# Two attention layers on one core: the outlook layer's values, head products and folding in another form

**Profile.** The page is one execution under the profiler, slowest core; times in us unless marked ns, Lnnn a source line. Parts: engine busy times, 40 slices in busy tenths (PEclk is TensorE's granted clock), DMA queues, the critical chain, the costliest instruction groups (busy, mean ns, idle before and its releaser), DMA issues. The chain is left out here.

```text
span 7946.2 us, 193906 instructions
## 1 busy us (share of the span) xinstructions
PE 7674.3 (97%) x74372; PEld 5867.1 (74%) x74372; DVE 5891.0 (74%) x8561; ACT 4120.0 (52%) x8995; POOL 1553.4 (20%) x1298
## 2 busy tenths in 40 slices
PE   7999999999999999999988999999999999999999
PEld 5777777777777777777766787787788778778777
DVE  6878787888878787888866667667767676766675
ACT  4555555555555555555544454445445445545543
POOL 1111111111111111111112222222222222222222
PEclk9999999999999999999998999999999999999999
DMA  1110101011111101011111122112212212221221
GB/s 41 38 48 24 48 24 48 24 48 33 40 46 26 48 24 48 24 48 31 42 36 55 49 70 75 57 56 75 67 47 73 75 53 60 75 66 48 75 70 48
DMA packets 95559, 394.69 MB, mean 50 GB/s; under 512 B 14066, under 2 KB 14962, under 8 KB 88883
## 3 DMA queue, kind: packets, MB, share of 16 engines
q1 hardware_dynamic: 95026, 387.29, 17.4%
HBM read 233.09 MB, written 154.14 MB: 49 GB/s over the span
## 5 line engine op out<-in xcount | busy, mean ns | idle before, releaser
L944 DVE STREAM_TRANSPOSE t<-z 96x2784 f32<-96x2784 f32 x384 | 1168.7, 3062 | 519.1 <-PE l_bank L979 436.4
L979 PE MATMUL l_bank<-t,v 96*32 96x87 f32 x21504 | 1322.6, 366 | 16.1 <-DVE t L944 16.1
L955 PEld LDWEIGHTS l_bank<-wv,xn 96*96 96x96 f32 x14336 | 1235.2, 165 | 88.5 <-ACT v L963 45.1
L955 PE MATMUL l_bank<-wv,xn 96*96 96x96 f32 x14336 | 1271.9, 249 | 29.4 <-ACT v L963 29.4
L979 PEld LDWEIGHTS l_bank<-t,v 96*32 96x32 f32 x21504 | 1132.3, 134 | 183.9 <-issue 35.9
L358 POOL TENSOR_TENSOR prob<-prob,rtotal 128x1176 f32<-128x1176 f32 x256 | 559.1, 2184 | 3568.4 <-DVE rtotal L353 3568.4
L240 PE MATMUL l_bank<-xn,wqkv 96*128 96x392 f32 (+1 forms) x3072 | 1080.0, 498 | 45.4 <-ACT q L251 41.8
L938 ACT ACTIVATE z<-a 32x252 f32<-32x252 f32 (+1 forms) x2304 | 928.6, 403 | 372.9 <-DVE t L944 189.6
L240 PEld LDWEIGHTS l_bank<-xn,wqkv 96*128 96x128 f32 (+1 forms) x3072 | 569.5, 189 | 532.8 <-ACT q L251 61.9
L274 PE MATMUL l_bank<-wqkv,xn 96*128 96x192 f32 (+1 forms) x4096 | 781.7, 332 | 0.0
L988 ACT ACTIVATE o<-l_bank 96x435 f32<-96x435 f32 (+1 forms) x768 | 384.9, 510 | 731.3 <-PE l_bank L979 729.7
(11 more groups left out here) (96 smaller groups left out, 10378.2 us busy)
## 6 DMA issues: line engine op xcount, KB each, us to landing
rows<-x_scratch SPq DMA_DIRECT2D x512, 294.0 KB, 3.6
x<-in_x SPq DMA_DIRECT2D x32, 2352.0 KB, 13.0
x_scratch<-x SPq DMA_DIRECT2D x32, 2352.0 KB, 10.6
out<-rows SPq DMA_DIRECT2D x256, 294.0 KB, 3.0
wqkv<-in_w_qkv SPq DMA_DIRECT2D x1, 436.5 KB
wa<-in_w_a SPq DMA_DIRECT2D x1, 364.5 KB, 3.4
mask_sb<-in_mask SPq DMA_DIRECT2D x1, 196.0 KB
rel_sb<-in_rel SPq DMA_DIRECT2D x1, 147.0 KB
```

The costliest lines, as they stand in the source:

```text
L944: dve.transpose(t[:, hs % TSLOTS, :], z[:, hs % ZSLOTS, :]).then_inc(t_ready, 1)
L955: mm = pe.matmul(VB[kb % 2][0:CH, k * CH:(k + 1) * CH], xn[:, s, kc, f, 2 * row:2 * row + K, :].rearrange("p r x -> p (r x)"), wv[:, kc, c ...
L979: mm = pe.matmul(OB[kb][32 * h:32 * h + 32, k * TC:(k + 1) * TC], v[:, row, HD * h:HD * (h + 1)], turned[:, :, row], start=True, stop=True)
```

**Old kernel.**

| what | before |
|---|---|
| time, median of 3 runs (lowest to highest) | 7948.89 us (7947.73 to 7952.66) |
| the profiled execution: its time, its span | 7947.97 us, 7946.2 us |
| granted TensorE clock, mean | 0.995 |
| TensorE matmuls, busy | 7674.3 us (97%) |
| VectorE, busy | 5891.0 us (74%) |
| ScalarE, busy | 4120.0 us (52%) |
| GpSimd, busy | 1553.4 us (20%) |
| turns on VectorE (L944), 96 x 2784 elements | 384 of 3062 ns |

**Reference program.**

```python
def _L1_conv_ref(x, Wv, Wa, ba, Wp, bp):        # x: 32 x 56 x 56 x 192, group-normed
    v = x @ Wv
    vp = jnp.pad(v, ((0, 0), (PAD, PAD), (PAD, PAD), (0, 0)))
    patches = jnp.stack([vp[:, i:i + STRIDE * h:STRIDE, j:j + STRIDE * w:STRIDE, :] for i in range(K) for j in range(K)], axis=3)
    patches = patches.reshape(Bn, h * w, KK, HEADS, HEAD_DIM)      # h = w = 28, KK = 9, 6 heads of 32
    pooled = x.reshape(Bn, h, STRIDE, w, STRIDE, C).mean(axis=(2, 4))
    a = (pooled.reshape(Bn, h * w, C) @ Wa + ba).reshape(Bn, h * w, HEADS, KK, KK) * SCALE
    a = jax.nn.softmax(a, axis=-1)
    out = jnp.einsum('bnhpq,bnqhd->bnphd', a, patches).reshape(Bn, h, w, KK, C)
    acc = jnp.zeros((Bn, Hn + 2 * PAD, Wn + 2 * PAD, C), x.dtype)
    for idx, (i, j) in enumerate((i, j) for i in range(K) for j in range(K)):
        acc = acc.at[:, i:i + STRIDE * h:STRIDE, j:j + STRIDE * w:STRIDE, :].add(out[:, :, :, idx, :])
    return acc[:, PAD:PAD + Hn, PAD:PAD + Wn, :] @ Wp + bp
x = x + _L0_conv_ref(_gn(x), ...)
x = x + _L1_conv_ref(_gn(x), ...)
```

**Change tried.** The second layer is rebuilt; the first is as it was. Values are made per four image rows of 16 columns (64 places), even heads on output partitions 0 to 63 and odd heads on 64 to 127, and stored as block-diagonal pairs in vbd. A head matmul takes 128 rows (a pair of heads, 64 places each) and up to three place rows as moving columns, and adds overlapping rows into the same PSUM columns (six units u of three banks an image, each with two 64-column tiles). The spread writes three kinds of z, 24 instructions for each unit of a head pair and an image half. ScalarE copies two rows of each place row straight into y and VectorE adds the third; GpSimd mends the seams between column quarters. Pooling moves to GpSimd, the logits' bias into their matmul, and the projection gives 128 output rows in two 64-column tiles.

```diff
-        def act_spread(act, i, hs):
...
-            for p0, p1 in ((0, 2 * K), (2 * K, KK)):
...
-                for qy in range(K):
...
-                    act.activation(diagonal, src, ACT.Copy).then_inc(z_ready if p0 else z_begun, 1)
+        SPREADS = [4, 6, 2]
+        BANDS = [[(0, 1, 0), (0, 2, 1)], [(1, 1, 0), (1, 2, 1), (0, 0, 1)], [(1, 0, 1)]]
+        def spread(act, k, g, hp, par, spair, qy, s2, last, signal):
...
+            p0, p1 = (2 * K, KK) if last else (0, 2 * K)
...
+                               [[first.ap[0][0], 32], [32 * step, p1 - p0], [2 * K * 32 + 2, JQ], [1, K]])
+            act.activation(diagonal, src[:, qy, p0:p1, :, :], ACT.Copy).then_inc(signal, 1)
+        def act_spread(act, i, g, hp, k):
+            unit = 2 * NHP * i + NHP * g + hp
+            act.wait_ge(a_ready, NHP * i + hp + 1)
+            at(act, t_ready, KINDS * (unit - 1) + ORDER.index(k) + 1)
+            for last in range(2):
+                if last:
+                    act.wait_ge(z_begun[k], SPREADS[k] * (unit + 1))
+                signal = z_ready[k] if last else z_begun[k]
+                for par in range(2):
+                    for spair, qy, s2 in BANDS[k]:
+                        spread(act, k, g, hp, par, spair, qy, s2, last, signal)
+        def dve_turn(dve, i, g, hp, k):
...
+            dve.transpose(t[:, hp, REGION[k]:REGION[k] + NCOL * 32].rearrange("p (y x l b) -> p x y b l", y=K, l=32, b=2),
+                          z[:, k, :].rearrange("p (x y b n) -> p x y b n", y=K, b=2, n=32)).then_inc(t_ready, 1)
...
-                for k, row in enumerate(bank_rows[kb]):
                     for kc in range(NC):
-                        mm = pe.matmul(VB[kb % 2][0:CH, k * CH:(k + 1) * CH],
-                                       xn[:, s, kc, f, 2 * row:2 * row + K, :].rearrange("p r x -> p (r x)"),
-                                       wv[:, kc, c * CH:(c + 1) * CH], start=(kc == 0), stop=(kc == NC - 1))
+                        for par in range(2):
+                            mm = pe.matmul(VB[kb % 2][64 * par:64 * par + 64, col:col + CH],
+                                           xn[:, kc, q, 4 * m:4 * m + 4, :].rearrange("p r x -> p (r x)"),
+                                           wv[:, kc, :].rearrange("p (h o d) -> p o h d", h=NHP, o=2)[:, par],
+                                           start=(kc == 0), stop=(kc == NC - 1))
...
+            for par in range(2):
+                rows64 = slice(64 * par, 64 * par + 64)
+                copy = act.activation(vbd[rows64, n0:n1, :, HD * par:HD * (par + 1)],
+                                      VB[kb % 2][rows64, 0:(n1 - n0) * CH]
+                                      .rearrange("p (n h d) -> p n h d", h=NHP, d=HD), ACT.Copy)
...
-                    for h in range(HC):
-                        turned = t[:, (HC * g + h) % TSLOTS, :].rearrange("p (n i) -> p n i", i=IP)
-                        mm = pe.matmul(OB[kb][32 * h:32 * h + 32, k * TC:(k + 1) * TC],
-                                       v[:, row, HD * h:HD * (h + 1)], turned[:, :, row],
-                                       start=True, stop=True)
+        def pe_unit(pe, i, u):
...
+                for n, (m, kind, nk, slot) in enumerate(STEPS[b]):
+                    for tile, (hp, q) in enumerate(UNITS[u]):
+                        lane = kind * NCOL * 32 + 2 * (16 * (q // 2) + m)
+                        first = t[:, hp, lane:lane + 1]
+                        moving = bass.AP(first.tensor, first.offset, [first.ap[0], [64, nk * NCOL // 2], [1, 2]])
+                        mm = pe.matmul(OB[k % 6][64 * tile:64 * tile + 64, slot * NCOL:(slot + nk) * NCOL],
+                                       vbd[:, V_TILES * (q % 2) + NM * (q // 2) + m, hp, :], moving,
+                                       start=(n == 0), stop=True, skip_group_check=True)
...
+        def act_copy(act, i, u, b):
...
+            act.activation(dst_y[:, 20 * b:20 * b + 2 * n, col:col + 16].rearrange("p (h r) x -> p h r x", r=2),
+                           bass.AP(first.tensor, first.offset, [first.ap[0], [NCOL, n], [16, 2], [1, 16]]),
+                           ACT.Copy).then_inc(copied, 1)
...
+        def dve_add(dve, i, u, b):
...
+            dve.tensor_tensor(dst, bass.AP(first.tensor, first.offset, [first.ap[0], [NCOL, n], [1, 16]]),
+                              dst, ALU.add).then_inc(folded, 1)
...
+                for kc in range(3):
+                    for half, (row, part64) in enumerate(tiles):
...
+                        tokens = (slice(0, ROW), slice(0, ROW // 2), slice(ROW // 2, ROW))[kc]
...
+                        mm = pe.matmul(OB[j % 6][64 * half:64 * half + 64, tokens],
+                                       wp_sb[:, kc, 64 * part64:64 * part64 + 64],
...
             def image(i, front, norms):        # ScalarE
+                for n, k in enumerate(ORDER):
+                    act_spread(act, i, 1, 0, k)
+                    act_copy(act, i, 0, n)
+                for b in range(UB):
+                    act_copy(act, i, 1, b)
+                for n, k in enumerate(ORDER):
+                    act_spread(act, i, 1, 1, k)
+                    act_copy(act, i, 2, n)
+                for n, k in enumerate(ORDER):
...
+                        act_values(act, i + 1, 0, 2 * n)
+                    act_spread(act, i, 1, 2, k)
...
+                        act_values(act, i + 1, 0, 2 * n + 1)
...
+                    act_exp(act, i + 1, 0)
+                    act_exp(act, i + 1, 1)
+                for u in (3, 4, 5):
+                    for b in range(UB):
+                        act_copy(act, i, u, b)
...
             def image(i, front, norms):        # TensorE
+                for u in range(3):
+                    pe_unit(pe, i, u)
...
+                    pe_values(pe, i + 1, 0)
                     pe_logits(pe, i + 1)
+                for u in range(3, NU):
+                    pe_unit(pe, i, u)
...
+                    pe_values(pe, i + 1, 1)
                 pe_proj(pe, i)
```

More of the change, by code:

```diff
@@ L682, in outlook_layer @@
         OB, VB = bank[0:6], bank[6:8]
[L683 to L688, removed]
+        NM = HN // 2
+        QS = 4
+        JQ = HALF // 2
+        XQ = 16
+        NHP = HEADS // 2
+        XP, NCOL = 8, 48
+        EVEN_A, ODD, EVEN_B = range(3)
+        KINDS = 3
+        ORDER = [ODD, EVEN_A, EVEN_B]
+        SPREADS = [4, 6, 2]
+        BANDS = [[(0, 1, 0), (0, 2, 1)], [(1, 1, 0), (1, 2, 1), (0, 0, 1)], [(1, 0, 1)]]
@@ L713, in outlook_layer @@
-        o = sb("o1", [CH, HN, TC])
+        NJ = 2 * JQ
+        AHP = NHP * KK * KK
+        UNITS = [((0, 0), (1, 0)), ((0, 2), (1, 2)), ((2, 0), (2, 2)),
+                 ((0, 1), (1, 1)), ((0, 3), (1, 3)), ((2, 1), (2, 3))]
+        NU = len(UNITS)
+        UB = 3
+        STEPS = [[(m, 0, 3, 2 * m) for m in range(4)] + [(4, 0, 2, 8)],
+                 [(4, 2, 1, 0)] + [(m, 0, 3, 2 * (m - 5)) for m in range(5, 9)] + [(9, 0, 2, 8)],
+                 [(9, 2, 1, 0)] + [(m, 0, 3, 2 * (m - 10)) for m in range(10, 13)] + [(13, 0, 2, 6)]]
@@ new lines, in outlook_layer @@
+        COPIES, ADDS = 4, 3
+        YFIX = 12
+        WRAPS = 3
+        PROJ = 12
+        NORMS = 8
+        rb = sb("rb", [128, 2, 3, ROW])
+        wv = sb("wv", [CH, NC, C])
+        wa = sb("wa", [CH + 1, NC, 2 * AHP])
+        wp_sb = sb("wp1", [128, 3, C])
+        bp = sb("bp1", [128, 2])
+        norm = sb("norm1", [CH, 2, B, NC])
+        xn = sb("xn1", [CH, NC, QS, RAS - 1, XQ])
+        y = [sb("y0", [128, RAS, RAS]), sb("y1", [128, RAS, 32])]
+        pooled = sb("pooled", [CH + 1, NC, NJ, 64])
@@ L729, in outlook_layer @@
[L729 to L738, removed]
+        o_raw, copied, folded = sem("o1_raw"), sem("copied"), sem("folded")
+        yfix, y_ready = sem("yfix"), sem("y_ready")
+        proj_raw, res_done = sem("proj1_raw"), sem("res1_done")
@@ L778, in act_norms @@
             act.wait_ge(normed, 10)
[L782 to L814, removed]
+        def norm_piece(n, o, q0, q1, x0, x1_, n0, n1):
+            c, first = n % NC, 2 * WIN * (n // NC) + SHIFT
+            dst = xn[:, c, q0:q1, first:first + 2 * WIN, x0:x1_]
+            v0, v1 = (q0 - 1, q1 - 1) if (o and x0 == 0) else (q0, q1)
+            return dst, rows[:, c, 2 * v0 + o:2 * v1 + o - 1:2, :, n0:n1]
@@ new lines, in dve_norm @@
+        def dve_norm(dve, i, n):
+            wait_norm(dve, i, n)
+            scale, shift = affine(i, n % NC)
+            dst, src = norm_piece(n, 1, 0, QS, 11, XQ, 0, 5)
+            dve.tensor_scalar(dst, src, scale, shift, ALU.mult, ALU.add)
+            dst, src = norm_piece(n, 1, 1, QS, 0, 4, 3, WIN)
+            dve.tensor_scalar(dst, src, scale, shift, ALU.mult, ALU.add)
+            c, first = n % NC, 2 * WIN * (n // NC) + SHIFT
+            dst = xn[:, c, 0, first:first + 2 * WIN, 1:4]
+            dve.tensor_scalar(dst, rows[:, c, NWIN - 1, :, 4:WIN], scale, shift, ALU.mult, ALU.add).then_inc(xn_raw, 1)
@@ L828, in dve_pool @@
```

(240 more changed lines are left out.)

468 lines of the change are left out of this document (189 added, 279 removed).

**Predicted.** ScalarE was to bound each second-layer image: 75 us of work plus some 23 us of waits, a period near 98 us. 7948 - 32 x 18.5 with a little more start-up gave 7360 us, between 7070 and 7680.

**Outcome.** The edit cost 1.3% of the run time.

| what | before | after |
|---|---|---|
| time, median | 7950.77 us (4 runs, 7947.73 to 7954.11) | 8051.75 us (4 runs, 8046.75 to 8057.73) |
| ratio, 95% interval | | 1.0127 [1.011, 1.0145] |
| profiled execution: time, span | 7947.97, 7946.2 us | 8046.75, 8045.0 us |
| granted TensorE clock, mean | 0.995 | 0.914 |

A forecast was written before the change was run, and what follows sets the result against it.

The forecast's parts named there:

- TensorE needs about 70 us an image: Second layer, TensorE's matmuls for one image: values 20 us, heads 21, projection 17, logits 12, at an estimated 0.45 ns a column.
- That makes ScalarE the longest engine: Second layer, ScalarE's work for one image: spreads 43 us, value copies 13, folding copies 9, norms 6, exp 3, together 75 us.
- Some 23 us of ScalarE waits, so a period near 98 us: Second layer's image loop: engines waiting for each other add some 23 us to ScalarE's work, giving a period near 98 us.
- A little more start-up: Small addition, given no size of its own, to the sum 7948 - 32 x 18.5 that gave 7360 us.
- The ring of spread, turn, heads and copy runs nearly serially: Slow case, second layer: over 45 us of waits on ScalarE's 75, period 121 us, about 8100 us; slower given 0.07.

**Why the prediction was wrong.**

It forecast 7360 us, 590 us faster; the kernel took 8051.75 us, 101 us slower.

**"TensorE needs about 70 us an image", after setting the pace before: the direction was right, the size too small.** Its matmul time fell from about 115 to 86 us an image. One part of the difference is the head matmuls: 192 of their records took 12.99 us at a granted clock of 0.95 (the stretch at 5052.14), so an image's 384 take about 26 us, where 21 were forecast. Most of the rest goes with the clock, which was 0.83 in the mean of the loop. These stretches of one image, in columns of us, busy time and records of TensorE, its weight loads, VectorE, ScalarE and GpSimd, then granted clock, DMA share and GB/s, show where it was low:

```profile
5121.40:5131.00 9.60, 9.60 (x134) 9.19 (x136) 5.82 (x15) 7.25 (x27) 4.48 (x6) 0.81 0.24 65
5131.00:5152.00 21.00, 12.72 (x196) 12.24 (x194) 9.34 (x9) 17.09 (x56) 8.74 (x13) 0.68 0.01 2
5152.00:5172.00 20.00, 15.07 (x150) 9.94 (x148) 12.80 (x16) 4.96 (x9) 0.00 (x0) 0.93 0.00 1
```

A clock of 0.68 is a mean of stretches at the two levels, 1.2 and 2.4 GHz. Two stretches of the values, one image earlier, show both:

```profile
5011.24 3.47 PE L970 MATMUL l_bank<-wv,xn 96*64 96x96 f32 x80
5020.81 3.47 PE L970 MATMUL l_bank<-wv,xn 96*64 96x96 f32 x40 [6.09 <-ACT vbd L984]
```

A 96-column record takes 3.47/80 = 43 ns in the first, at a granted clock of 1.00, and 3.47/40 = 87 ns in the second, at 0.50, after 6.09 us of idle time. The Trainium skill, "TensorE: Matmul & The Clock Gate", section "What's actually happening", says that the clock is halved when the engine has been idle. The trace agrees, by the two rows. An image's 448 value records took 25.9 us in all (the five stretches from 5130.79 on); at 43 ns each they would take 19.4.

**"That makes ScalarE the longest engine", at 75 us: wrong in rank, 8 us too large in size.** It was busy for 67.3 us of a 119.7 us stretch, less than TensorE's 86. Neither is the bound: ScalarE was idle for 52 us, TensorE for 34.

**"Some 23 us of ScalarE waits, so a period near 98 us": this step failed.** It placed every engine's list by durations and named the waits for z, for the units' matmuls and for the logits, but it gave the transfers no time at all. ScalarE's waits were 52 us, not 23, and the period, from one image's place in the timeline to the next's, was 119.4 us. With all transfers taken out of the image loop the kernel took 7520 us, a period of 102.8 us, 5.4% faster than before; the tail, from the first projection matmul to the next image's second stretch of head matmuls, shrank from 42.8 to about 27 us, and the rest of the image stayed at some 76 us. **So the main cause that the change lost rather than won is the tail of each image: 16.6 us of waiting for transfers through two-slot buffers, on top of a chain of 102.8 us that TensorE's savings no longer shorten.** 102.8 + 16.6 is 119.4 us, just above the 116.5 of before.

The 102.8 us lie near the forecast's 98 partly by luck. Without transfers ScalarE was busy for 67.4 us and idle for 35.4 of that period: the waits without transfers were 12 us too small in the forecast, and the 75 us of work were 8 too large. The longest of these waits is that of the exp for VectorE's work on the logits, 384.9 us in 24.4 images, 15.8 us each.

What makes the transfers cost so much was looked for with three more runs. Leaving out only the norm loads gave 9.8 us an image, leaving out only the residual rows' loads and stores gave 1.7, both 16.6: two rings (closed rounds in which each step waits for the one before) share the tail, and where the residual one alone is taken away the other still ends last. That other ring runs through lists that each engine follows in order: load, ScalarE's norm, the spread behind it, VectorE's turn, the residual, VectorE's norm, and only then the next load into the freed buffer. Moving the norms ahead in the two lists, with the same work and the same transfers, gave 7836 us, 1.4% faster than before. So 6.7 of the 16.6 us are a matter of the order of the lists alone. The other 9.9 us were not taken apart: a norm load's way from issue to landing is a step of the ring each time round, and no run made it shorter. The small pieces did not show there: packets under 512 bytes rose from 14,066 to 419,794, but a norm load (147 KB) lands 3.2 us after its issue in the median and a residual load of 294 KB 3.4, where the row load of before (294 KB) took 3.6.

The Trainium skill, "DMA: Bandwidth & Descriptors", section "Rules for kernel authors", advises to issue a transfer early, compute, and wait for it late. The trace agrees, in that ScalarE's wait for norm loads fell from 16.6 to 8.7 us an image when the loads' releasers came earlier.

**"A little more start-up": too small.** The first head matmul of the second layer, before and after (TensorE's timeline, first the kernel before):

```profile
4163.35 0.58 PE L749 MATMUL l_bank<-mv,gmat 96*96 96x64 f32 x2 [17.30 <-DMA ba<-in_b_a]
...
4230.45 10.38 PE L979 MATMUL l_bank<-t,v 96*32 96x87 f32 x168 [16.10 <-DVE t L944]
```

The kernel after:

```profile
4181.73 0.55 PE L766 MATMUL l_bank<-mv,rb 96*96 96x64 f32 x2 [34.26 <-DVE y L1248]
...
4256.76 10.70 PE L1007 MATMUL l_bank<-t,vbd 128*64 128x144 f32 x128 [16.66 <-DVE t L951]
```

It comes 26.3 us later, where the forecast's sum left about 4; 18.4 of them are there at the first statistics matmul, which now waits for VectorE to clear the new tiles. The other 72.5 of the 98.8 us between the two spans lie in the images: the periods of the loop are about 3 us longer each, and the last image, which has no next one to prepare, gives some 31 us back (its projection follows the one before it by 70.6 us, where it was 102.0).

**"The ring of spread, turn, heads and copy runs nearly serially", the way to the other side, with 121 us an image and 8100 us: near in time, by this ring only in part.** The time came out near this, but 16.6 us an image of it go through the rings with the transfers. The spreads do lie on the chain before the tail: without the shorter half of them (18.7 us of ScalarE's time an image) the kernel took 7716 us, 10.5 us an image less, with the tail nearly unchanged (41.2 us).

What stays open: how the some 76 us of an image outside the tail split into ScalarE's, VectorE's and TensorE's shares, what the halved clock costs on that chain, and what makes up the 9.9 us that the new order of the lists did not win; about 2 of the 16.6 us may be the gap at the turn of the loop that the last section tells of.

**What to carry to other kernels.**

When a change takes the bound off one engine, place the transfers too: for each buffer write down which instruction frees it, and follow that instruction's place in its engine's list until the ring closes. A small buffer whose releaser stands behind work that waits for the next load is a serial loop, even where each transfer is short. Put the releaser as early in its list as its data allow, and judge two coupled rings by removing both as well as each alone, since one alone can show almost nothing (1.7 us here, of 16.6).

**What the runs showed of the hardware that was not expected.**

At the turn of the image loop ScalarE stood idle for 3.57 us (5119.86) with no releaser in the profile; without any transfers in the loop the wait at that place was 1.33 us and was put down to VectorE's turn. Over 29 images the gap was 2.0 to 4.0 us (3.2 in the mean) with the transfers, and 1.1 to 1.4 us (1.3) without. In all 29 it ends 1.2 to 1.7 us after an 8 KB packet of the instruction queue q14 has landed, and without transfers 1.3 to 1.5 us after; with the transfers that packet starts 0.3 to 2.0 us after ScalarE's last norm, without them 0.4 to 0.7 us before its end. That reads as ScalarE's next instructions coming late, behind the transfers, some 2 us an image; no run tried it.

The 32-partition spreads follow size only weakly: 260 ns for 63 elements, 326 for 126, so by these two about 194 ns of each do not go with the size, and twice as many spreads of half as many elements each cost 37.7 us an image (941.4 us in 25 images), where the kernel before took 29 (749.7 us in 25.8 images).
